# Row maxima by tiles of 32 queries of four heads, and part of the first batch's maxima placed in its own exponential pass

## What was changed

- The maximum pass goes by tiles of 32 queries of four heads (128 rows). A unit holds two such tiles with together 512 keys, and there are 34 units to a batch in two halves of 17 (`max_parts`). The mask matmul has 32 columns for each tile.
- The roles of the operands are exchanged: the queries stand in separate rows with zeros elsewhere (`qZ`), and the four heads share `kT`. `qZ` is laid out as [head, query within its tile, tile], so that neighbouring queries lie 16 elements (64 bytes) apart. The maximum pass loads its weights from it with that step, and the exponential pass streams it through the array as the moving operand with that step.
- The row maxima go by DMA straight from their tile into two rows of `qZ`, half a batch at a time; the transposes and ScalarE's copy are gone.
- Of the first batch's 34 units 23 stay ahead of its exponential pass; the other 11 and the 34 of the second batch go among its slots.

```diff
@@ -98,7 +98,11 @@
...
 N_UNITS = UNITS * NG
-A_SLOTS, A_FIRST = 34, 3
+ROWS = SEQ // TILE
+MAX_UNITS = 2 * (ROWS // 2) + 1
+N_MAX = HALF * MAX_UNITS
+A_SLOTS, A_FIRST = 33, 3
+MAX_BEFORE = 23
...
@@ -114,11 +118,30 @@
...
-def beside(slot):
+def max_parts(n):
+
+    half, i = divmod(n, MAX_UNITS)
+    if i == MAX_UNITS - 1:
+        return [(HALF * half + j, ROWS // 2 - 1, SEQ // 2 * j) for j in range(HALF)]
+    j, a = divmod(i, ROWS // 2)
+    t = HALF * half + j
+    if a == ROWS // 2 - 1:
+        return [(t, ROWS - 1, 0)]
+    return [(t, a, 0), (t, ROWS - 2 - a, TILE * (a + 1))]
+
+
+def beside(b, slot):
+
+    if b == 0:
+        todo = [(0, n) for n in range(MAX_BEFORE, N_MAX)] + [(1, n) for n in range(N_MAX)]
+        first, slots = 1, N_UNITS - 3
+    else:
+        todo = [(b + 1, n) for n in range(N_MAX)]
+        first, slots = A_FIRST, A_SLOTS
     def until(n):
-        return min(N_UNITS, A_FIRST + (N_UNITS - A_FIRST) * n // A_SLOTS)
-    return range(until(slot) if slot else 0, until(slot + 1))
+        return min(len(todo), first + (len(todo) - first) * n // slots)
+    return todo[until(slot) if slot else 0:until(slot + 1)]
...
@@ -312,16 +335,16 @@
...
         x_hi, x_lo, qs, ks = parts[:, 0, :], parts[:, 1, :], parts[:, 2:4, :], parts[:, 0:2, :]
-        qT = [sb(f"qT{i}", [P, NG, SEQ], FP32R) for i in range(2)]
-        with nc.sbuf_tensor("kZ0", [P, NH, SEQ], FP32R) as kZ_0, nc.sbuf_tensor("kZ1", [P, NH, SEQ], FP32R) as kZ_1:
-            kZ = [kZ_0, kZ_1]
-        beside_kZ = [sb(f"beside_kZ{i}", [P, NH * SEQ]) for i in range(2)]
-        ab_all = [beside_kZ[1][:, (CH + c) * SEQ:(CH + c + 1) * SEQ].rearrange("p (t d) -> p t d", t=NT) for c in range(CH)]
-        last_sums = [beside_kZ[0][:, c * 2 * NT * ROW:(c + 1) * 2 * NT * ROW].rearrange("p (t k n) -> p t k n", t=NT, k=2)
+        kT = [sb(f"kT{i}", [P, NG, SEQ], FP32R) for i in range(2)]
+        with nc.sbuf_tensor("qZ0", [P, NG, NQ, TILE, ROWS], FP32R) as qZ_0, nc.sbuf_tensor("qZ1", [P, NG, NQ, TILE, ROWS], FP32R) as qZ_1:
+            qZ = [qZ_0, qZ_1]
+        beside_qZ = [sb(f"beside_qZ{i}", [P, NH * SEQ]) for i in range(2)]
+        ab_all = [beside_qZ[1][:, (CH + c) * SEQ:(CH + c + 1) * SEQ].rearrange("p (t d) -> p t d", t=NT) for c in range(CH)]
+        last_sums = [beside_qZ[0][:, c * 2 * NT * ROW:(c + 1) * 2 * NT * ROW].rearrange("p (t k n) -> p t k n", t=NT, k=2)
                      for c in range(CH - 1)] + [sums[:, :, :, :]]
...
         Z_SIZE = 2 * NT * ROW
-        zz_0 = [beside_kZ[0][:, c * Z_SIZE:(c + 1) * Z_SIZE] for c in range(CH - 1)] + [beside_kZ[1][:, 0:Z_SIZE]]
+        zz_0 = [beside_qZ[0][:, c * Z_SIZE:(c + 1) * Z_SIZE] for c in range(CH - 1)] + [beside_qZ[1][:, 0:Z_SIZE]]
         zz_0 = [z.rearrange("p (k t n) -> p k t n", k=2, t=NT) for z in zz_0]
...
@@ -533,23 +552,19 @@
...
                 engine.wait_ge(bias_in[u], 16 * (1 + NQ))
-                engine.wait_ge(att_cst, 1)
             else:
...
             groups = slice(HALF * h, HALF * (h + 1))
-            engine.dma_start(qT[u][ROW_MAX:ROW_MAX + 2 * NQ, groups, :].bitcast(FP32),
-                         zeros_max.bitcast(FP32).unsqueeze(1)
-                         .to_broadcast([2 * NQ, HALF, SEQ])).then_inc(operands_in[h].sem, 16)
             q_src, k_src = (qs_first, ks_first) if early(b, 0) else (qs, ks)
...
             for r in range(3):
-                engine.dma_start(qT[u][BLOCK * r:BLOCK * (r + 1), groups, :].bitcast(FP32),
-                             q_src[rows_h:rows_h + P // 2, Q_PARTS[r], :].bitcast(FP32)).then_inc(operands_in[h].sem, 16)
+                engine.dma_start(kT[u][BLOCK * r:BLOCK * (r + 1), groups, :].bitcast(FP32),
+                             k_src[rows_h:rows_h + P // 2, K_PARTS[r], :].bitcast(FP32)).then_inc(operands_in[h].sem, 16)
                 for q in range(NQ):
                     row, src = BLOCK * r + HD * q, rows_h + HD * HALF * q
-                    engine.dma_start(kZ[u][row:row + HD, NG * q + HALF * h:NG * q + HALF * (h + 1), :].bitcast(FP32),
-                                 k_src[src:src + HD * HALF, K_PARTS[r], :].bitcast(FP32)).then_inc(operands_in[h].sem, 16)
+                    engine.dma_start(qZ[u][row:row + HD, groups, q, :, :].bitcast(FP32),
+                                 q_src[src:src + HD * HALF, Q_PARTS[r], :].bitcast(FP32)).then_inc(operands_in[h].sem, 16)
...
@@ -594,11 +609,13 @@
...
-            def maxima(b, u):
-
-                wait(sp, max_rows, b)
-                sp.dma_start(qT[u][ROW_MAX:ROW_MAX + 2 * NQ, :, :].bitcast(FP32),
-                             mT.bitcast(FP32)).then_inc(max_in.sem, 16)
+            def maxima(b, u, h):
+
+                wait(sp, max_split, b, 3 * (h + 1))
+                for part in range(2):
+                    for t in range(HALF * h, HALF * (h + 1)):
+                        sp.dma_start(qZ[u][ROW_MAX + part:ROW_MAX + part + 1, t, :, :, :].bitcast(FP32),
+                                     mx2[:, part, t, :]).then_inc(max_in[h].sem, 16)
...
@@ -943,7 +960,7 @@
...
                     wait(act, abel_added, 0)
-                a_(qf, ps_m[1][:, :], ACT.Identity, bias=cols[:, C_QBS:C_QBS + 1], scale=SCALE).then_inc(q_out.sem, 1)
+                a_(qf.rearrange("p (i a) -> p a i", a=ROWS), ps_m[1][:, :].rearrange("p (a i) -> p a i", a=ROWS), ACT.Identity, bias=cols[:, C_QBS:C_QBS + 1], scale=SCALE).then_inc(q_out.sem, 1)
...
@@ -1747,33 +1753,32 @@
...
-                t, i = divmod(n, UNITS)
-                kind, q = list(units())[i]
                 wait(dve, a_scores, b, n + 1)
...
                     wait(dve, max_split, b - 1)
-                src = ps_a[n % NA]
-                if kind == "full":
-                    v.tensor_reduce(mx[:, 3, q, t:t + 1], src[:, :], AX.X, ALU.max).then_inc(reduced.sem, 1)
-                elif kind == "mixed":
-                    v.tensor_reduce(mx[:, 2, q, t:t + 1], src[:, 0:384], AX.X, ALU.max)
-                    v.tensor_reduce(mx[:, 0, q, t:t + 1], src[:, 384:512], AX.X, ALU.max).then_inc(reduced.sem, 1)
+                src, parts_ = ps_a[n % NA], max_parts(n)
+                t, a, _ = parts_[0]
+                if n % MAX_UNITS == MAX_UNITS - 1:
+                    last = v.tensor_reduce(mx[:, t:t + HALF, a], src[:, :].rearrange("p (h n) -> p h n", h=HALF), AX.X, ALU.max)
                 else:
-                    v.tensor_reduce(mx[:, 1, q:q + 2, t], src[:, :].rearrange("p (h n) -> p h n", h=2),
-                                    AX.X, ALU.max).then_inc(reduced.sem, 1)
-
-            def maxima(b):
-                run = Run(dve, max_split, b)
-                wait(dve, reduced, b)
-                run.step(v.tensor_scalar(mx_h[:, :, :, :], mx[:, :, :, :], -1.0, None, ALU.mult))
+                    for t, a, col in parts_:
+                        last = v.tensor_reduce(mx[:, t, a:a + 1], src[:, col:col + TILE * (a + 1)], AX.X, ALU.max)
+                last.then_inc(reduced.sem, 1)
+                if n % MAX_UNITS == MAX_UNITS - 1:
+                    maxima(b, n // MAX_UNITS)
+
+            def maxima(b, h):
+
+                run, t = Run(dve, max_split, b), slice(HALF * h, HALF * (h + 1))
+                run.done = 3 * h
+                wait(dve, reduced, b, MAX_UNITS * (h + 1))
+                run.step(v.tensor_scalar(mx_h[:, t, :], mx[:, t, :], -1.0, None, ALU.mult))
                 run.join()
                 if not early(b, 0):
-                    wait(dve, max_transposed, b - 1)
-                mh = mx_h[:, :, :, :].bitcast(FP32)
-                run.step(v.tensor_copy(mx2[:, :, :, 0, :], mh))
-                run.step(v.scalar_tensor_tensor(mx2[:, :, :, 1, :], mx[:, :, :, :], -1.0, mh,
-                                                ALU.mult, ALU.subtract))
-                run.end()
+                    wait(dve, max_in[h], b - 1)
+                mh = mx_h[:, t, :].bitcast(FP32)
+                run.step(v.tensor_copy(mx2[:, 0, t, :], mh))
+                run.step(v.scalar_tensor_tensor(mx2[:, 1, t, :], mx[:, t, :], -1.0, mh, ALU.mult, ALU.subtract))
...
@@ -2198,42 +2186,23 @@
...
                     wait(pe, y_weighted, 0)
-                head = NG * q + t
-
-                def rows_keys(outp, query_tile, h, keys, start):
-                    mm(outp, qT[u][:, t, query_tile * P:(query_tile + 1) * P], kZ[u][:, h, 0:keys],
-                       start=start, stop=False, skip_group_check=(kind != "full"))
-
-                if kind == "full":
-                    rows_keys(bank_[:, :], 3, head, 4 * P, True)
-                elif kind == "mixed":
-                    rows_keys(bank_[:, 0:3 * P], 2, head, 3 * P, True)
-                    rows_keys(bank_[:, 3 * P:4 * P], 0, head, P, False)
-                else:
-                    rows_keys(bank_[:, 0:2 * P], 1, head, 2 * P, True)
-                    rows_keys(bank_[:, 2 * P:4 * P], 1, head + NG, 2 * P, False)
-                masks(bank_, kind, mask_qk, (3 * P, 2 * P, P)).then_inc(a_scores.sem, 1)
-
```

(154 more changed lines are left out.)

2 lines of the change are left out of this document (removed).

## What the kernel has to compute

```python
q = (x @ q_w + q_b).reshape(B, T, NH, HD).transpose(0, 2, 1, 3)        # NH = 16, HD = 8, T = 512
att = einsum('bhqd,bhkd->bhqk', q, k) / sqrt(HD)
att = att + slopes[:, None, None] * (key_index - query_index)
att = where(causal, att, -inf)
att = softmax(att)
y = einsum('bhqk,bhkd->bhqd', att, v).transpose(0, 2, 1, 3).reshape(B, T, C)
out = y @ o_w + o_b
```

## Baseline

| what | value |
|---|---|
| time, median of 3 runs | 961.03 us (960.17 to 967.59) |
| profiled execution, own time | 960.89 us |
| its span | 959.1 us |
| mean granted clock of TensorE | 0.874 of full speed |
| busy: TensorE matmul | 722.8 us (75%) |
| busy: VectorE | 564.1 us (59%) |
| busy: GpSimd | 495.8 us (52%) |
| busy: ScalarE | 414.5 us (43%) |
| chain that ended last: TensorE / VectorE / issue | 50% / 17% / 12% |

### Profiler output for the unedited kernel

One profiled execution on the slowest core, in us unless ns is written; L12 is line 12 of the kernel. 1 busy time (PEld: TensorE's weight loads), 2 busy tenths in 40 slices (PEclk: granted clock), 3 DMA queues, 4 the chain that ended last, 5 costly groups with the idle time before them and its releaser, 6 DMA issues.

```text
span 959.1 us, 18357 instructions
## 1 busy us (share of the span) xinstructions
PE 722.8 (75%) x5103; PEld 540.9 (56%) x5103; DVE 564.1 (59%) x2051; ACT 414.5 (43%) x931; POOL 495.8 (52%) x600
## 2 busy tenths in 40 slices
PE   2467662877688889898998989898987657867770
PEld 1357551867677556464655556465644356756770
DVE  2674453465753887575866767675871114655438
ACT  3153200443345046454554646454555524524340
POOL 2665560465376315273747557463534615465652
PEclk9677766997899879899999999999998969887885
DMA  8511122469325620304022130303100225222344
GB/s 236 166 60 52 60 82 67 149 169 267 97 76 139 182 72 20 88 1 116 25 71 69 32 108 14 86 9 79 28 15 24 90 75 145 64 86 81 101 164 147
DMA packets 84143, 86.59 MB, mean 90 GB/s; under 512 B 14561, under 2 KB 66412, under 8 KB 83692
## 3 DMA queue, kind: packets, MB, share of 16 engines
q1 hardware_dynamic: 64952, 50.14, 19.7%
q0 software_dynamic: 9312, 21.58, 6.7%
q10 hardware_dynamic: 9780, 13.69, 5.4%
HBM read 46.23 MB, written 31.92 MB: 81 GB/s over the span
## 4 chain that ended last, share of the span: by engine, by line
PE 50%; DVE 17%; issue 12%; ACT 5%; SPq 5%; another core or an unknown queue 4%; DMA 4%; ACTq 3%; DVEq 0%; POOL 0%; POOLq 0%
PE bank L2106 7%; PE bank L2276 7%; PE bank L2204 7%; PE bank L2251 7%; PE bank L2120 5%; PE pair L2047 3%; SPq L654 2%; DVE mx L1757 2%; ACT arena L1133 1%; DMA arena<-z_rows 1%; PE pair L2299 1%; PE bank L1959 1%; DVE mx L1759 1%; PE bank L2080 1%
## 5 line engine op out<-in xcount | busy, mean ns | idle before, releaser
L1194 ACT ACTIVATE arena<-bank 128x512 f32<-128x512 f32 x320 | 185.5, 600 | 183.1 <-PE bank L2251 152.5
L833 POOL DMA_INDIRECT y_rows<-arena x160 | 164.5, 1028 | 157.7 <-DVE arena L1630 124.1
L864 POOL TENSOR_SCALAR_AFFINE_SELECT arena<-arena 128x256 f32<-128x256 f32 (+1 forms) x192 | 94.7, 517 | 190.8 <-ACT arena L1194 190.7
L2251 PE MATMUL bank<-qT,kZ 128*128 128x512 f32 (+3 forms) x512 | 157.7, 380 | 11.0 <-ACT arena L1194 8.4
L2204 PE MATMUL bank<-kZ,qT 128*128 128x512 f32 (+3 forms) x512 | 150.9, 364 | 14.3 <-DVE mx L1760 6.5
L1133 ACT ACTIVATE arena<-bank,hidden_bias 128x128 f32<-128x128 f32 x320 | 91.7, 371 | 133.5 <-PE bank L2106 81.3
L2106 PE MATMUL bank<-arena 128*128 128x128 f32 x640 | 105.3, 315 | 29.2 <-issue 11.1
L2120 PE MATMUL bank<-w_rot,arena 128*128 x640 | 108.1, 309 | 22.3 <-ACT arena L1133 17.1
L2204 PEld LDWEIGHTS bank<-kZ,qT 128*128 128x128 f32 x512 | 90.1, 202 | 60.8 <-issue 19.5
L1757 DVE TENSOR_REDUCE mx<-bank 128x1 f32<-128x512 f32 x128 | 87.4, 683 | 51.4 <-PE bank L2178 51.2
L2106 PEld LDWEIGHTS bank<-arena 128*128 128x128 f32 x640 | 92.1, 221 | 38.4 <-issue 25.7
(11 more groups left out here) (269 smaller groups left out, 1203.0 us busy)
## 6 DMA issues: line engine op xcount, KB each, us to landing
arena<-z_rows SPq DMA_DIRECT2D x160, 66.0 KB
kZ<-bias_k_r ACTq DMA_DIRECT2D x8, 1024.0 KB
qT<-parts SPq DMA_DIRECT2D x42, 128.0 KB
kZ<-parts SPq DMA_DIRECT2D x168, 32.0 KB
sums<-y_rows SPq DMA_DIRECT2D x7, 528.0 KB, 5.6
beside_kZ<-y_rows SPq DMA_DIRECT2D x7, 528.0 KB, 3.8
y_rows<-arena POOLq DMA_INDIRECT x160
z_rows<-in_spare SPq DMA_DIRECT2D x4, 528.0 KB
```

What stands on the lines that cost most here:

```text
L833: g_.indirect_dma_start(y_rows[run], bass.IndirectOffsetOnAxis(x_[:, t, Z_PLACE:Z_PLACE + 1].bitcast(I32), 0), y_[:, t, :], None).then_inc ...
L864: g_.affine_select(out=cut, in_=cut, compare_op=ALU.is_ge, fill=0.0, base=0, pattern=[[0, 2], [0, blocks], [1, P]], channel_multiplier=-1) ...
L1194: a_(dst, src, ACT.Exp).then_inc(exp_ok.sem, 1)
L2251: return mm(outp, kZ[u][:, h, lo:lo + P], qT[u][:, t, lo:SEQ], start=start, stop=True, skip_group_check=(kind != "full"))
```

## Expected

TensorE was taken to pace the middle of attention, VectorE the stretch ahead of the first exponential pass. Saving 13 us ahead and 18 us in batches 1 to 6 makes 31 us, hence 930 us, range 911 to 985.

## On the chip

The kernel now needs 1.6% more time.

The changed kernel takes 978.04 us (median of 10 runs, 973.27 to 982.90); the kernel before took 963.38 us beside it (median of 10). The ratio is 1.0157 with a 95% interval of 1.0126 to 1.0188: slower by 1.6%. The profiled execution took 975.4 us, its span is 973.6 us, and the mean granted clock is 0.885.

The account below looks back on a forecast made before the run.

Parts of the forecast that it names:

- the forecast's rival: Exponential pass: queries streamed 64 bytes apart cost twice 0.46 ns a column, about 985 us; slower by over 1% given 0.35.
- batches 1 to 6 save 4.2 us each if all of it counts: Middle of attention, TensorE: 9088 fewer columns at 0.46 ns save about 4.2 us a batch; 70% counted, 18 us.
- the likeliest case: Whole kernel: 31 us saved, 930 us; faster by over 1% given 0.57.
- 13 us off the start: Ahead of the first exponential pass: fewer reductions and a hidden last hop let it start 13 us earlier.
- the shorter row of reductions: First batch, ahead of its exponential pass: 23 units of about 0.8 us instead of 40 reductions of 28.6 us.
- the last hop: First batch: a DMA of 3.0 us behind transposes and a copy, now to hide behind units 18 to 23.
- about eats what that batch saves: First batch's exponential pass: its slots carry 45 units instead of 40, which about cancels that batch's saving.
- TensorE sets the pace in the middle: Middle of attention: TensorE is busy 49.4 us of a 54.5 us batch, VectorE 38.1, ScalarE 30.1.
- VectorE was forecast to change little: Each batch's reductions: 28 two-tile units and six single reductions take 27.3 us, against 28.6.

## Afterwards

### Why the prediction was wrong

Forecast were 930 us and a range of 911 to 985; the kernel went from 963.4 to 978.0 us, slower by 1.6%. The time lies in the range only because the range reached up to the time of the forecast's rival; the direction was wrong.

**Main cause.** The new layout puts neighbouring queries 64 bytes apart, and TensorE reads them with that step in two places: as the streamed operand of the exponential pass and as the weights of the maximum pass. The 512-column matmul of the exponential pass went from 487 to 665 ns on average, and the weight load of the maximum pass from 202 to 308 ns. With the stream alone read in memory order the kernel took 950.97 us (0.9893 of the kernel before), with the weights alone 959.67 us (0.9976), with both 935.00 us (0.9684; 95% interval 0.9620 to 0.9747). These three compute another attention, as queries are read in another order and all slopes of the position bias are zero; their instructions and shapes are those of the changed kernel. So the stepped reads cost about 45 us (39 to 52 by the intervals), the stream about 25 and the weights about 17. With the same instructions and no stepped read the kernel is 3% faster than before; with the steps it is 1.6% slower. A control with zero slopes and both steps kept took 1.0132 of the kernel before, so it is the order of reading that counts.

**The step that failed: "batches 1 to 6 save 4.2 us each if all of it counts".** The forecast counted mask columns, score columns and reductions, and took an unchanged price for a column, 0.46 ns. By the traces batches 1 to 6 took 341.3 us after and 323.9 before, 17 us more and not 18 us less. With both operands in memory order they took 302.6 us, 21 us less than before, or 3.5 us a batch. So the count of columns was sound in the main, and the price was not: read with the step, the 512-column matmul takes 665 ns where it takes 493 in memory order. The forecast set the likeliest case on a read rate that, as it said itself, no row showed. Two slips in the count had little weight: a batch has 2048 mask columns and not 2176, since four of its 34 units hold one tile and not two, and its reductions took 29.7 us before, not 28.6.

**Close to 930 without the steps, in part by luck.** The 935 us are near the forecast, but not term by term. In that run's trace batches 1 to 6 gave 21 us (forecast 18) and the part ahead 10 (forecast 13), the first batch lost 7.5 us (forecast about even), 5.7 us came from the work ahead of the first reduction, which the change hardly touches and which varies by up to 8 us between runs, and the rest took 3 us longer.

**The rival that came true, and its size.** The way to slower that the forecast named was this stream, at twice the price of a column, some 5 us net a batch and 985 us in all. The stepped column cost less than that: 665 against 493 ns for 512 columns, 0.34 ns more for each where the rival had 0.46 more, and batches 1 to 6 grew by 2.9 us each. The forecast left out the other half of the mechanism, the stepped weight load. It is 106 ns longer than before, which for 64 loads is 6.8 us a batch. Some 17 us over the eight batches, about 2 us a batch, came through; most of the rest lies beneath running matmuls: in a middle batch of 57.3 us TensorE's matmuls are busy 55.7 us and its weight loads 38.1, so at least 36 us of the loads overlap matmuls. And the last batch, which has no maximum pass to save on, still streams with the step: 41.4 us against 37.9, and 38.0 with the stream in memory order.

The Trainium skill, on the page "Advanced Engine Details and Errata", section "Memory Cachelines", says that SBUF has lines of 16 bytes, that an access to a different line each time pays a penalty, and that how far one can step depends on the type. These traces agree in the direction, and give the size for 4-byte elements 64 bytes apart: 1.35 times for the 512-column stream, 1.47 times for the weight load (308 against 209 ns). How the price changes with a smaller step, and whether the lines are the reason, no run here shows.

**The first batch: "13 us off the start".** The exponential pass began 23.5 us after the first reduction and not 33.6: 10.1 us, so roughly right in size. The forecast added 10 us for the shorter row of reductions and 3 us for the last hop, the way of the maxima into the operand, which was to hide behind units 18 to 23. The row took 17.9 us against 27.4, as forecast. The hop did not hide: from the last reduction to the first exponential it was 5.7 us, against 6.2 before. The first half's maxima were ready at 321.4 us, but were issued at 325.9 behind the next batch's operands in SyncE's queue, and TensorE sat idle 5.8 us until they landed. In a run with all 34 units ahead that hop took 2.9 us and the whole stretch 26.6, so the 11 units that moved gave only 3.1 us.

**The first batch's slots: "about eats what that batch saves".** The forecast took batch 0 as even. It took 60.7 us against 49.0 before, and 48.4 with the 11 units put back ahead, so the units cost 12 us in the slots. Of these 12 us TensorE was busy some 8 longer (56.3 against 48.1) and idle 4 longer (4.4 against 0.3). The idle time is for the most part a queue: the second half's maxima, ready only at 341.4 us, hold SyncE's queue, the next batch's operands behind them land at 358.3 us, ScalarE waits 4.3 us for them, and TensorE sits idle 3.4 us behind ScalarE. The clock is in the busy time: TensorE was granted 0.50 (1.2 GHz of 2.4) from the first reduction until 336.9 us, 4.6 us into the batch, and again from 357.4 to 364.2 us, a fall that came in the 3.4 us in which it sat idle; with all units ahead it was at 0.50 for the first 2.5 us of the batch alone. Over the batch that is 0.91 against 0.97. A middle batch takes 57 us with 34 units beside it and the last batch 41 without any, which gives an estimate of some 5 us for 11 units; how the 8 us divide between them and the clock was not measured. As a whole the placing cost: with all units ahead the kernel took 1.0088 of the kernel before, against 1.0157.

**What held.** TensorE sets the pace in the middle: busy 49.7 of 54.8 us before, 55.7 of 57.3 after, 46.8 of 51.5 with both reads in order. VectorE was forecast to change little, and did: 38.4 us busy in a middle batch before, 37.5 after.

### What to carry to other kernels

When a change keeps the instruction count and the shapes but alters the layout of an operand, price the layout: look whether the innermost step of what TensorE reads is still one element, as stream and as weights, and if no row shows that step, put a price for it into the sum itself and not only into a rival. A layout that makes a transfer cheap (here 64 contiguous bytes for the maxima) can cost the engine that reads it: here the reads cost about 45 us, and the whole stretch ahead of the first exponential, of which the transfer is a part, got 10 us shorter. Work that is moved off a serial stretch into slots brings its transfers along: see what stands in the same in-order queue ahead of them and behind them.

### What the runs showed of the hardware

- An fp32r operand streamed with 64 bytes between neighbouring columns: 665 ns for the 512-column matmul against 493 ns in memory order; the other shapes grow too (384 columns 520 against 407 ns, 256 columns 420 against 325 ns).
- A weight load of 126x128 with that step: 308 ns against 209 to 215 ns in memory order. Only about a third of that difference reached the time: 17 us in the kernel, about 2 us of some 6 a batch. In a middle batch at least 36 of the 38 us of weight loads lie beneath matmuls.
- The two costs add within the intervals: 25 and 17 us alone, 45 us (39 to 52) together.
- A row of small DMAs holds its queue while it is issued: eight writes of the maxima, 8 KB each, took SyncE about 0.6 us each to issue, and the operands behind them waited.
